# One list for the entry of a causal attention, and other places for exponential, transposes and norms in six local layers

## The chip, the cores and the metric

The kernel runs on one Trainium2 chip, on 8 cores, each with its own TensorE (PE), VectorE (DVE), ScalarE (ACT), GpSimd (POOL) and SyncE (SP, here a queue for DMAs). The cores don't talk to each other: each computes 256 of the 2048 output rows. The metric is the device time of the slowest core, in microseconds.

## What is computed

The reference modulates a sequence of 2048 tokens of width 128, runs causal attention with 16 heads of 64 on it, and then six layers of local attention (window 32) with a gated feed-forward block:

```python
mod = (silu(c) @ wmod)                     # sa, ca, ga, sb, cb, gb
h = layernorm(x) * (1 + ca) + sa
x = x + ga * attention(layernorm(h) * gamma + beta)   # RoPE, causal softmax, Wo
h = layernorm(x) * (1 + cb) + sb
for i in range(6):
    h = local_attention(shift_tokens(h)) + h          # l2 norms, rotary, softmax over 64 keys
    h = feed_forward(shift_tokens(h)) + h             # layernorm, W1, a * gelu(gate), W2
x = x + gb * h
```

So two layernorms stand one behind the other ahead of the projections, and each local layer has one.

## The kernel before

**Causal attention.** Tokens lie in the free dimension, 128 channels in the partitions, in four chunks of 512 (NCH = 4; "chunk NCH" in the code means the queries, which come from chunk 3). ENTRY1 (line 66) lists the eight norms, as (0, chunk) for the first layernorm and (1, chunk) for the second; four of the second kind are mixed in between those of the first. A norm is: centring by a matmul (`centre`, line 544), a square on ACT (`squares`, 442), the variance by a matmul (`variance`, 551), logarithm and exponential on ACT (`deviation`, 449 and 451), and a product on DVE (760) that writes xn; the second norm of a chunk then has an `affine` on ACT (457) with gamma and beta. Ahead of them ACT takes the exponential of c, DVE makes silu, PE the six modulation columns (558) and their mean (561); one semaphore, small_in, counts the loads of c, wmod, gamma and beta, all issued by SP, and everything waits for all four.

After the eighth norm a loop of five turns begins, in the order NCH, 3, 0, 1, 2: `project` is four matmuls (586) into a PSUM slot; DVE multiplies them with the cosines and sines (773, four products) and subtracts (780), POOL adds the other half (`rotate`, 397), ACT rounds the result to the high part (`round_high`, 477), DVE subtracts that for the low part (`split`, 787), and PE and ACT make the values (597, 502). DMAs copy high and low rows into the operands of head 0: the queries and the low rows from SP (338 to 354), the first half of the keys from ACT's queue (482), the second half at the end from SP (360). `roped` has two buffers. Then come eight maxima (PE 617, DVE 792), the row of maxima (630, 512) and the scores (644, 645), exponentials (494) and sums, 16 heads of 16 key blocks, in an order that `attention_steps` writes out by hand and all engines walk in step; the copies for heads 1 to 15 are issued by SP (370 to 377), two heads ahead.

`keep_busy` (570) are matmuls without use on PE: 12 ahead of each projection from the third on, 50 and 4 ahead of the maxima, 20 ahead of the row.

**Local layers.** `layers_steps` (line 929) writes one list for all engines: 50 items (blocks of up to 96 queries for 8 heads), each with five places. At a place stand the item's own steps, and then `fill` adds pieces of the projections of later phases (`project`, `squares`, `rescale`) and one piece of the feed-forward block. Before:

```python
elif place == 1:
    if weighed < j - 1:
        weigh()
    steps.append(("exp", j))
elif place == 2 and turned < j:
    turn(0)
elif place == 3:
    steps.append(("divide", j))
    if turned < j:
        turn(1)
```

Item j is: PE scores (1412, 1421) and values (1395); DVE maximum (1574) and difference (1578); ACT exponential (1293); DVE sum (1584) and reciprocal (1588), POOL division (1256): the step `divide`. One item later PE transposes in two halves (`turn`, 1438) that share a PSUM bank, each copied by ACT (1318); two items later PE weighs (1451) and ACT copies (1310). Where nothing stands between the two turns, ten fillers do (`idle`, 1353).

The norm of the feed-forward block: mean (1477), difference on DVE into the SBUF tile center (1605), square on ACT, variance on PE (1486), logarithm from PSUM and exponential into the SBUF tile rstd_l (1331, 1333), after the logarithm the PSUM bank is free; then DVE multiplies center and rstd_l (1614) and applies gain and bias (1624). `ffn_pieces` (line 921) has ten pieces: mean, variance, normalise, three gates, gelu, product, an empty one, down.

Of the kernel before, what the change touches and what calls it, by code (L numbers as in the profile page):

```python
# [18 lines left out]
P = 128  # L19
# [46 lines left out]
ENTRY1 = [(0, 3), (0, 0), (0, 1), (1, 3), (0, 2), (1, 0), (1, 1), (1, 2)]  # L66
# [25 lines left out]

def attention_steps():
# [3 lines left out]
    for before, c in zip([None] + ORDER1, ORDER1 + [None]):  # L97
        steps += [("project", 0, c)] if c is not None else []
        steps += [("split", 0, before)] if before is not None else []
        steps += [("values", 0, before)] if before in range(NCH) else []  # L100
    steps += [("max", 0, i, k) for k in range(2) for i in range(QB)] + [("row", 0)]
# [74 lines left out]
def causal_attention(nc, io, keep):  # L176

    with ExitStack() as ctx:
# [53 lines left out]
        rstd = [pt[:, PT_BUFFERS - 2 + i, :] for i in range(2)]  # L232

        small_in, ident_in, const_in, pads_in, pads_ready, wv_in, wo_in = (sem(n) for n in ("small_in", "ident_in", "const_in", "pads_in", "pads_ready", "wv_in", "wo_in"))
# [4 lines left out]
        identb_ready = sem("identb_ready")  # L239
        centring_ready, centred, squared, var_full, rstd_ready, normed, xn_ready = (  # L240
            sem(n) for n in ("centring_ready", "centred", "squared1", "var_full", "rstd_ready1", "normed1", "xn_ready1"))
        slot_full = sem("slot_full")

        emptied = {k: sem(f"emptied_{k}") for k in SLOT_KINDS}
        roped_ready, half_ready, high_ready, low_ready = sem("roped_ready"), sem("half_ready"), sem("high_ready"), sem("low_ready")
# [10 lines left out]
        def count_through(kind, n):  # L256

            return sum(s[0] == kind for s in SLOT_STEPS[:n + 1])
# [29 lines left out]
        def centre_bank(e):  # L288
            return ps[:, (6, 7, 4, 3)[e % 4], :]

        def variance_bank(e):
            return ps[:, (5, 2)[e % 2], :]
# [8 lines left out]

        def split_tiles(c):
            return (qhigh, qlow, slice(0, CH)) if c == NCH else (khigh, klow, chunk(c))

        @block.sync
        def _(sp):
            sp.dma_start(ident[:], io["ident"]).then_inc(ident_in, 16)
            sp.dma_start(ccol[:, 0:1], io["c"].rearrange("a p -> p a")).then_inc(small_in, 16)
            first, *rest = [c for ln, c in ENTRY1 if not ln]
            sp.dma_start(xraw[first], io["xT"][:, chunk(first)]).then_inc(x_in[first], 16)  # L310
            sp.dma_start(wmod, io["wmod"]).then_inc(small_in, 16)
            for c in rest:
                sp.dma_start(xraw[c], io["xT"][:, chunk(c)]).then_inc(x_in[c], 16)
            sp.dma_start(cols[:, 0:1], io["gamma"].rearrange("(p a) -> p a", a=1)).then_inc(small_in, 16)
            sp.dma_start(cols[:, 1:2], io["beta"].rearrange("(p a) -> p a", a=1)).then_inc(small_in, 16)
# [1494 lines left out]
```

## Time and profile before

| | before |
|---|---|
| device time, three runs | 1070.52 us median (1069.13 to 1070.77) |
| the profiled execution | 1070.69 us, its span 1068.9 us on core 0 |
| spans of the cores | 1058.0 to 1068.9 us |
| PE, DVE, ACT, POOL busy in the span | 92%, 73%, 48%, 44% |

Shares are averages over stages: the entry (to about 74 us), the 16 heads (to some 540), the local layers. The page's busy share of PE includes its fillers. A wait of an engine costs time only where that engine is the one that paces the stage.

### The profile page before, as it was taken

Reading aid. Unit: us, or ns where it says so; the run is one execution under the profiler, and the core shown is the slowest. Engines: PE = TensorE matmul, PEld = TensorE weight load, DVE = VectorE, ACT = ScalarE, POOL = GpSimd, SP = SyncE. Lnnn points to the kernel's source line nnn. Section 1 sums busy time; section 2 is a strip of 40 time slices with the busy share of each in tenths; the row PEclk is TensorE's granted clock in tenths of the full one; section 3 lists DMA queues with packets and bytes.
Section 4 is the critical chain, followed back from the end, with each engine's and each line's share of the span. In section 5 each row is a group of like instructions: output and inputs, shape, how many; then the busy total and the mean of one; then the engine's idle time right before and its main releaser. Section 6 shows DMA issues by size and latency. Waiting matters only on the chain. (4 is left out here: it accounts for less than half of the span.)

```text
span 1068.9 us, 19813 instructions; the slowest of 8 cores (1058.0 to 1068.9 us)
## 1 busy us (share of the span) xinstructions
PE 978.9 (92%) x7220; PEld 652.2 (61%) x7220; DVE 775.7 (73%) x1135; ACT 518.1 (48%) x984; POOL 468.8 (44%) x409
## 2 busy tenths in 40 slices
PE   5779999998999999998898899999999999998997
PEld 2454445444544454456676677677777777777876
DVE  3776986699569957646775788688878877876663
ACT  3524434444534444443544556366665655664542
POOL 4123783378428843646342344333434434432310
PEclk9999999999999999998989999899999999999999
DMA  7147125413531354307000004000400400400000
GB/s 212 35 107 170 33 64 122 91 30 73 120 75 29 75 119 102 52 3 173 1 2 2 1 2 100 2 1 2 100 2 2 100 1 2 100 2 2 1 2 6
DMA packets 85071, 56.51 MB, mean 53 GB/s; under 512 B 57744, under 2 KB 67438, under 8 KB 84078
## 3 DMA queue, kind: packets, MB, share of 16 engines
q1 hardware_dynamic: 84592, 54.72, 22.8%
q8 instruction: 59, 0.97, 0.4%
q10 hardware_dynamic: 384, 0.52, 0.2%
q14 instruction: 36, 0.29, 0.1%
HBM read 23.63 MB, written 0.13 MB: 22 GB/s over the span
## 5 line engine op out<-in xcount | busy, mean ns | idle before, releaser
L494 ACT ACTIVATE pt<-ps 128x460 f32<-128x460 f32 (+3 forms) x256 | 126.9, 519 | 202.5 <-PE ps L645 147.0
L412 POOL TENSOR_TENSOR keysum<-pt,keysum 128x460 f32<-128x460 f32 (+3 forms) x148 | 174.0, 1175 | 104.6 <-ACT pt L494 91.5
L792 DVE TENSOR_REDUCE mpart<-ps 128x1 f32<-128x1024 f32 (+3 forms) x128 | 139.9, 1118 | 59.6 <-PE ps L617 39.9
L1256 POOL TENSOR_TENSOR probs<-probs,rden_l 86x944 f32<-86x944 f32 (+4 forms) x50 | 87.6, 1751 | 207.5 <-DVE rden_l L1588 207.5
L1247 POOL TENSOR_TENSOR rot<-parts 128x344 f32<-128x344 f32 (+6 forms) x96 | 89.5, 937 | 142.4 <-DVE parts L1557 142.2
L644 PE MATMUL ps<-qx,kx 128*128 128x460 f32 (+3 forms) x256 | 119.6, 467 | 14.1 <-ACT pt L494 9.8
L663 PE MATMUL ps<-pt,vv 128*64 128x460 f32 (+3 forms) x512 | 110.5, 543 | 0.0
L1421 PE MATMUL ps<-qk 32*86 32x118 f32 (+4 forms) x1600 | 103.5, 267 | 4.7
L1421 PEld LDWEIGHTS ps<-qk 32*86 32x86 f32 (+4 forms) x1600 | 82.7, 148 | 32.9 <-issue 17.9
L644 PEld LDWEIGHTS ps<-qx,kx 128*128 128x128 f32 x256 | 48.9, 191 | 76.4 <-issue 62.0
L1376 PE MATMUL ps<-xa,shared_a 128*128 128x204 f32 (+13 forms) x384 | 81.8, 345 | 12.1 <-DVE parts L1557 4.9
L645 PE MATMUL ps<-qm,km 128*128 128x460 f32 (+3 forms) x256 | 91.9, 359 | 0.0
L1299 ACT ACTIVATE vb<-ps 118x512 f32<-118x512 f32 (+4 forms) x50 | 29.9, 597 | 121.2 <-PE ps L1395 121.1
L1386 PE MATMUL ps<-square,headones 128*128 128x204 f32 (+13 forms) x384 | 82.3, 338 | 3.7 <-ACT square L1273 2.2
L1376 PEld LDWEIGHTS ps<-xa,shared_a 128*128 128x128 f32 x384 | 62.7, 196 | 26.8 <-issue 11.7
L811 DVE TENSOR_TENSOR keysum<-pt,keysum 128x460 f32<-128x460 f32 (+2 forms) x76 | 66.9, 880 | 8.8 <-ACT pt L494 7.5
L1386 PEld LDWEIGHTS ps<-square,headones 128*128 128x128 f32 x384 | 62.2, 191 | 14.3 <-ACT square L1273 11.2
L1557 DVE TENSOR_TENSOR parts<-ps,shared_b 128x344 f32<-128x344 f32 (+7 forms) x96 | 49.1, 560 | 28.7 <-ACT square L1273 23.7
L1574 DVE TENSOR_REDUCE negmax<-ps 86x8 f32<-86x944 f32 (+4 forms) x50 | 54.9, 1098 | 20.7 <-PE ps L1421 20.6
L1565 DVE SCALAR_TENSOR_TENSOR qk<-rnorm,rot 128x344 f32<-128x344 f32 (+6 forms) x96 | 69.1, 748 | 0.2 <-DVE xb L1539 0.2
L617 PE MATMUL ps<-kx,qx 64*128 64x512 f32 x128 | 60.6, 488 | 7.8 <-DVE parts L773 3.8
L1273 ACT ACTIVATE square<-ps 128x344 f32<-128x344 f32 (+6 forms) x96 | 46.1, 480 | 32.4 <-PE ps L1376 31.8
(170 smaller groups left out, 1911.2 us busy)
## 6 DMA issues: line engine op xcount, KB each, us to landing
kx<-shared_a SPq DMA_DIRECT2D x48, 128.0 KB, 2.4
km<-shared_a SPq DMA_DIRECT2D x48, 128.0 KB, 2.4
kx<-shared_b SPq DMA_DIRECT2D x24, 256.0 KB, 3.4
shared_a<-in_Wqkv SPq DMA_DIRECT2D x24, 256.0 KB, 6.3
qx<-shared_c SPq DMA_DIRECT2D x64, 64.0 KB, 2.0
wv_l<-in_Wqkv SPq DMA_DIRECT2D x6, 512.0 KB, 6.0
wo_l<-in_Wo SPq DMA_DIRECT2D x6, 512.0 KB, 5.7
qm<-shared_c SPq DMA_DIRECT2D x32, 64.0 KB, 2.8
```

Source lines behind the costliest of these rows:

```text
L412: nc.gpsimd.tensor_tensor(out, new, old, ALU.mult if first else ALU.add).then_inc(summed[False], 1)
L494: nc.scalar.activation(pt[:, (KB * n + kb) % PT_BUFFERS, q], score_bank(x)[:, q], ACT.Exp, scale=DH ** -0.5).then_inc(pt_ready, 1)
L644: nc.tensor.matmul(bank[:, q0:CH], kx[u][:, keys], qx[u][:, q0:CH], start=True, stop=False)
L645: mm = nc.tensor.matmul(bank[:, q0:CH], km[u][:, keys], qm[u][:, q0:CH], start=False, stop=not own)
L663: nc.tensor.matmul(out_bank(h)[DH * half:DH * half + DH, q], vv[:, b, h % GROUP, :], pt[:, (KB * h + b) % PT_BUFFERS, q], start=b < 2, sto ...
L792: nc.vector.tensor_reduce(mpart[:, h % 2, i, k:k + 1], slot(n)[:, 0:k1 - k0], AX.X, ALU.max)\
L1247: nc.gpsimd.tensor_tensor(rot[:, u, :, 0:cols], parts[:, u, 0, :, 0:cols], parts[:, u, 1, ::-1, 0:cols], ALU.add).then_inc(added, 1)
L1256: nc.gpsimd.tensor_tensor(buf, buf, rden[0:queries, j % 2, :].unsqueeze(2) .to_broadcast([queries, HEADS_AT_ONCE, keys]), ALU.mult).then_i ...
L1376: mm = nc.tensor.matmul(halves(use)[:, f, :], wqk[:, l % 2, i % 2 * 2 + f, quad:quad + P], xa[l % 2][:, c0:c0 + cols], start=True, stop=True)
L1386: mm = nc.tensor.matmul(side(n["side"])[:, 0:cols], headones[:], square[:, tile_no(p, i) % TILE_BUFFERS, f, 0:cols], start=f == 0, stop=f ...
L1421: mm = nc.tensor.matmul(banks[0:queries, r, b, d, 0:keys], qk[row:row + HALF, p % PHASE_BUFFERS, 2 * d, f, q0:q0 + queries], qk[row:row + ...
L1565: nc.vector.scalar_tensor_tensor(out=qk[:, p % PHASE_BUFFERS, i, :, 0:cols], in0=rnorm[:, tile_no(p, i) % TILE_BUFFERS, 0:cols].unsqueeze( ...
```

## The change

In the entry the eight norms, the modulation and the five projections become one hand-written list, ENTRY_ORDER, in place of a norm loop and then a projection loop. All four first norms come ahead of the second ones, projections start while later norms run, the low parts of the five chunks go from DVE to POOL, rotations wait for two of the four products, `roped` has a tile for each turn (in pt and keysum), the values go to banks 6 and 7, c, wmod, gamma and beta are loaded from ACT's queue with semaphores of their own, all key copies of head 0 are issued by SP, and fillers on zeros stand ahead of the first matmul. In the local layers the exponential goes behind the first turn, `divide` behind the second, gelu into the piece of the last gate, and the norm's exponential is written into the PSUM bank of the variance, which is then held until xn is ready.

```diff
-ENTRY1 = [(0, 3), (0, 0), (0, 1), (1, 3), (0, 2), (1, 0), (1, 1), (1, 2)]
+ENTRY1 = [(ln, c) for ln in range(2) for c in (3, 0, 1, 2)]
+RSTD_BUFFERS = 4
+CENTRE_BANKS, CENTRE_AFTER = (6, 7, 4, 3, 6, 7, 4, 6), {4: 0, 5: 1, 6: 2, 7: 4}
+VARIANCE_BANKS, VARIANCE_AFTER = (5, 2, 5, 2, 5, 5, 5, 5), {2: 0, 3: 1, 4: 2, 5: 4, 6: 5, 7: 6}
...
+ENTRY_ORDER = [("centre", 0), ("square", 0), ("variance", 0), ("centre", 1), ("square", 1), ("deviation", 0), ("modulate",), ("variance", 1),
+               ("centre", 2), ("square", 2), ("shift",), ("deviation", 1), ("norm", 0), ("centre", 3), ("variance", 2), ("square", 3),
...
+               ("square", 5), ("deviation", 4), ("norm", 3), ("norm", 4), ("centre", 6), ("variance", 5), ("square", 6), ("affine", 4), ("deviation", 5),
+               ("norm", 5), ("centre", 7), ("project", 0, NCH), ("variance", 6), ("square", 7), ("affine", 5), ("deviation", 6),
+               ("project", 0, 3), ("norm", 6), ("variance", 7), ("affine", 6), ("deviation", 7), ("high", 0, NCH),
+               ("project", 0, 0), ("norm", 7), ("low", 0, NCH), ("affine", 7), ("high", 0, 3), ("project", 0, 1), ("high", 0, 0),
+               ("low", 0, 3), ("project", 0, 2), ("first_values", 3), ("high", 0, 1), ("low", 0, 0), ("first_values", 0), ("max", 0, 0, 0), ("max", 0, 1, 0),
+               ("high", 0, 2), ("low", 0, 1), ("low", 0, 2), ("first_values", 1), ("max", 0, 2, 0), ("max", 0, 3, 0), ("first_values", 2),
+               *(("max", 0, i, 1) for i in range(QB)), ("row", 0)]
...
@@ SyncE, n == 0
+                    for t, c in enumerate(ORDER1):
+                        sp.wait_ge(high_ready, t + 1)
...
+                        if t >= 2:
+                            sp.wait_ge(low_ready, t - 1)
+                            copy_low(b, rows, ORDER1[t - 2])
+                    for t in range(CHUNKS - 2, CHUNKS):
+                        sp.wait_ge(low_ready, t + 1)
+                        copy_low(b, rows, ORDER1[t])
@@ GpSimd
+                if g == 0:
+                    gp.wait_ge(crossed_ready, t + 1)
...
+            def low_part(g, c):
+                high, low, at = split_tiles(c)
+                gp.wait_ge(high_ready, turn_of(g, c) + 1)
+                nc.gpsimd.tensor_tensor(low[:, :, at], roped_tile(g, c), high[:, :, at], ALU.subtract).then_inc(low_ready, 1)
@@ ScalarE
+            nc.scalar.dma_start(ccol[:, 0:1], io["c"].rearrange("a p -> p a")).then_inc(c_in, 16)
+            nc.scalar.dma_start(wmod, io["wmod"]).then_inc(wmod_in, 16)
...
             nc.scalar.preload_act_table_set(EXP_LN)
-            act.wait_ge(small_in, 64)
+            act.wait_ge(c_in, 16)
@@ TensorE
+            pe.wait_ge(zeros_ready, 1)
+            fill_zeros(44)
             pe.wait_ge(centring_ready, 1)
...
-                    keep_busy(50 if (i, k) == (0, 0) else 4)
+                    keep_busy({(0, 0): 16, (2, 0): 0, (0, 1): 0}.get((i, k), 8))
@@ VectorE, project
+                products = [(0, 0, cosT), (1, 1, sinT), (2, 1, cosT), (3, 0, sinT)]
+                for k, f, table in products[2:] + products[:2] if g == 0 else products:
                     ins = nc.vector.tensor_tensor(parts[:, k, :], slot(n)[:, f * CH:(f + 1) * CH], table[:, at], ALU.mult)
+                    if g == 0 and k == 3:
+                        ins.then_inc(crossed_ready, 1)
@@ local layers, the list
     return [[("mean", l, s)], [("variance", l, s)], [("normalise", l, s)],
-            *([("gate", l, s, m)] for m in range(len(HID_TILES))), [("gelu", l, s)], [("product", l, s)], [], [("down", l, s)]]
+            [("gate", l, s, 0)], [], [("gate", l, s, 1)], [("gate", l, s, 2), ("gelu", l, s)], [("product", l, s)], [], [("down", l, s)]]
...
-            elif place == 1:
-                if weighed < j - 1:
-                    weigh()
+            elif place == 1 and weighed < j - 1:
+                weigh()
+            elif place == 2:
+                if turned < j:
+                    turn(0)
                 steps.append(("exp", j))
-            elif place == 2 and turned < j:
-                turn(0)
-            elif place == 3:
+            elif place == 3 and turned < j:
+                turn(1)
+            elif place == 4:
                 steps.append(("divide", j))
-                if turned < j:
-                    turn(1)
@@ local layers, ScalarE, variance
-                    nc.scalar.activation(rstd[:, 0:w], rstd[:, 0:w], ACT.Exp, scale=-0.5).then_inc(rstd_ready, 1)
+                    nc.scalar.activation(side(use)[:, 0:w], rstd[:, 0:w], ACT.Exp, scale=-0.5).then_inc(rstd_ready, 1)
@@ local layers, VectorE, normalise
-                    nc.vector.tensor_tensor(center[:, 0:w], center[:, 0:w], rstd[:, 0:w], ALU.mult).then_inc(normed, 1)
+                    scaled = side(use)[:, 0:w]
+                    nc.vector.tensor_tensor(scaled, center[:, 0:w], scaled, ALU.mult).then_inc(normed, 1)
...
-                    nc.vector.tensor_scalar(xn[:, 0:w], center[:, 0:w], ffcols[:, l % 2, 0:1], ffcols[:, l % 2, 1:2],
-                                            ALU.mult, ALU.add).then_inc(xn_ready, 1)
+                    nc.vector.tensor_scalar(xn[:, 0:w], scaled, ffcols[:, l % 2, 0:1], ffcols[:, l % 2, 1:2],
+                                            ALU.mult, ALU.add).then_inc(side_free[use % 2], 1)
```

## Rows read from the trace of the kernel before

**Rows 1.** Spans of the cores and mean granted TensorE clock: the slowest core
```profile
core 0: 1068.9 us, clock 0.980
```

**Rows 2.** Busy time by stretch: length, PE, PEld, DVE, ACT, POOL, PEclk, DMA, GB/s
```profile
0.00:36.10 36.10, 22.83 (x50) 10.49 (x50) 13.43 (x37) 18.06 (x29) 11.12 (x10) 1.00 0.59 162
36.10:64.00 27.90, 21.37 (x136) 14.86 (x136) 25.83 (x32) 9.87 (x10) 8.75 (x5) 0.94 0.19 45
...
74.40:545.00 470.60, 436.06 (x2221) 237.76 (x2222) 340.36 (x407) 203.65 (x381) 266.98 (x227) 0.98 0.35 78
545.00:1066.00 521.00, 490.64 (x4744) 384.35 (x4742) 387.01 (x652) 285.61 (x563) 181.93 (x167) 0.98 0.10 22
```

**Rows 3.** Timeline of the entry: start, us, engine, line, tiles, idle before
```profile
6.48 2.04 PE L544 MATMUL ps<-x1T,centring 128*128 128x512 f32 x2 [6.48 <-DMA x1T<-in_xT]
...
11.80 0.20 ACT L434 ACTIVATE ccol<-ccol 128x1 f32<-128x1 f32 x1 [9.78 <-DMA cols<-in_beta]
...
27.19 0.67 ACT L442 ACTIVATE ots<-ps,cols 128x512 f32<-128x512 f32 x1
27.32 0.75 DVE L760 SCALAR_TENSOR_TENSOR xn<-ps,cols,pt 128x512 f32<-128x512 f32 x1 [0.98 <-ACT pt L451]
...
29.01 0.80 ACT L457 ACTIVATE xn<-xn,cols 128x512 f32<-128x512 f32 x1
...
36.08 0.68 DVE L773 TENSOR_TENSOR parts<-ps,cosT 128x512 f32<-128x512 f32 x1
```

**Rows 4.** Timeline of the projections, rotation and split of a chunk
```profile
36.31 1.95 PE L586 MATMUL ps<-xn,wqk 128*128 128x512 f32 x4 [1.22 <-DVE xn L760]
...
38.59 0.69 DVE L780 TENSOR_TENSOR roped<-parts 128x512 f32<-128x512 f32 x1
38.73 1.68 POOL L397 TENSOR_TENSOR roped<-parts 128x512 f32<-128x512 f32 x1 [17.47 <-DVE parts L773]
...
50.30 1.06 ACT L477 ACTIVATE shared_a<-roped 128x1024 fp32r<-128x1024 f32 x1 [1.69 <-POOL roped L397]
```

**Rows 5.** Instructions of lines 787, 397 and 1614: count, ns min/median/max
```profile
L787 DVE TENSOR_TENSOR shared_b<-roped,shared_a x16: 1210/2191/2291, 49.1 to 359.7; 128x1024 fp32r<-128x1024 f32 x16
...
L397 POOL TENSOR_TENSOR roped<-parts x20: 1262/1673/1769, 38.7 to 358.5; 128x512 f32<-128x512 f32 x20
...
L1614 DVE TENSOR_TENSOR center<-center,rstd_l x12: 339/1538/1817, 588.1 to 1056.5; 128x172 f32<-128x172 f32 x6, 128x258 f32<-128x258 f32 x1, 128x222 f32<-128x222 f32 x1, 128x188 f32<-128x188 f32 x1
```

**Rows 6.** Timeline from the last maxima of head 0 to head 1's first
```profile
69.88 3.09 DVE L792 TENSOR_REDUCE mpart<-ps 128x1 f32<-128x768 f32 x3
...
71.21 1.14 SPq L370 DMA_DIRECT2D qx<-shared_c  x2
...
74.44 0.45 PE L644 MATMUL ps<-qx,kx 128*128 128x460 f32 x1 [0.77 <-ACT qm L512]
...
78.15 0.70 PE L617 MATMUL ps<-kx,qx 64*128 64x512 f32 x1 [1.27 <-DMA km<-shared_a]
```

**Rows 7.** DMA issues: count, KB of each, median us from issue to landing
```profile
kx<-shared_b SPq DMA_DIRECT2D x32, 64.0 KB, 2.0
```

**Rows 8.** Timeline of one plain item of the local layers
```profile
567.95 0.99 ACT L1293 ACTIVATE probs<-probs 86x944 f32<-86x944 f32 x1
...
569.34 0.51 PE L1438 MATMUL ps<-ident,probs 86*118 86x86 f32 x4 [0.98 <-ACT probsT L1318]
...
570.42 1.76 POOL L1256 TENSOR_TENSOR probs<-probs,rden_l 86x944 f32<-86x944 f32 x1 [4.23 <-DVE rden_l L1588]
...
574.08 0.51 PE L1438 MATMUL ps<-ident,probs 86*118 86x86 f32 x4
```

**Rows 9.** Busy, mean ns and idle by line, of TensorE and VectorE, 545 to 1066
```profile
L1438 PE MATMUL ps<-ident,probs 86*118 86x86 f32 (+4 forms) x384 | 45.5, 240 | 6.2 <-ACT probsT L1318 5.1 <-POOL probs L1256 0.3
...
L1565 DVE SCALAR_TENSOR_TENSOR qk<-rnorm,rot 128x344 f32<-128x344 f32 (+5 forms) x84 | 58.5, 726 | 0.2 <-DVE xb L1539 0.2
L1557 DVE TENSOR_TENSOR parts<-ps,tables 128x344 f32<-128x344 f32 (+7 forms) x96 | 45.5, 524 | 20.2 <-ACT square L1273 12.5 <-PE ps L1376 6.0 <-POOL rot L1247 1.5
```

More of the change, by code:

```diff
@@ L90 @@
 VALUES_AT = [6, 10, 13, 3]
+ENTRY_ORDER = [("centre", 0), ("square", 0), ("variance", 0), ("centre", 1), ("square", 1), ("deviation", 0), ("modulate",), ("variance", 1),
+               ("centre", 2), ("square", 2), ("shift",), ("deviation", 1), ("norm", 0), ("centre", 3), ("variance", 2), ("square", 3),
+               ("deviation", 2), ("norm", 1), ("centre", 4), ("variance", 3), ("square", 4), ("deviation", 3), ("norm", 2), ("centre", 5), ("variance", 4),
+               ("square", 5), ("deviation", 4), ("norm", 3), ("norm", 4), ("centre", 6), ("variance", 5), ("square", 6), ("affine", 4), ("deviation", 5),
[5 more added lines that the diff above has]
+               *(("max", 0, i, 1) for i in range(QB)), ("row", 0)]
 def attention_steps():
     steps = []
[L97 to L101, printed above, removed]
+    steps += ENTRY_ORDER
     steps += [("scores", 0, kb) for kb in range(AHEAD)]
@@ L256, in count_through @@
         def count_through(kind, n):
-            return sum(s[0] == kind for s in SLOT_STEPS[:n + 1])
+            return sum(s[0] == kind for s in SLOT_STEPS[:n + 1]) + (NCH if kind == "values" else 0)
         def wait_slot_free(engine, n):
@@ L361, in _ @@
+                        copy_low(b, rows, c)
                 else:
@@ L458, in affine @@
                         .then_inc(xn_ready, 1)
-            squares(0)
-            for e in range(len(ENTRY1)):
-                if e + 1 < len(ENTRY1):
-                    squares(e + 1)
-                deviation(e)
-                if e:
-                    affine(e - 1)
-            affine(len(ENTRY1) - 1)
             def round_high(g, c):
@@ L532, in _ @@
                     values(*args)
+                elif kind in ("square", "deviation", "affine", "first_values"):
+                    {"first_values": first_values, "square": squares, "deviation": deviation, "affine": affine}[kind](*args)
         @block.tensor
@@ L565, in _, with modulate, shift @@
-            variance(len(ENTRY1) - 1)
+            def modulate():
+                pe.wait_ge(wmod_in, 16)
+                pe.wait_ge(modded, 1)
+                for j in range(NMOD):
+                    mm = nc.tensor.matmul(ps[:, 0, j:j + 1], wmod[:, j * DIM:(j + 1) * DIM], ccol[:, 4:5], start=True, stop=True)
+                mm.then_inc(modded, 1)
+            def shift():
+                pe.wait_ge(mod_taken, 1)
+                nc.tensor.matmul(ps[:, 1, 0:1], means[:], modc[:, SA:SA + 1], start=True, stop=True).then_inc(modded, 1)
```

229 lines of the change are left out of this document (123 added, 106 removed).

## The prediction

> **What bounds the kernel now.** I read the core spans first, then the busy time by stage, then the timeline of the first 79 us, then one plain item of the local layers and TensorE's waits there. The profiled execution took 1070.69 us around a span of 1068.9 us on core 0 [rows 1], so 1.8 us lie outside the span; it is 0.2 us above the median of the three runs, 1070.52. The sum below is made against 1070.7. The busy table shows three regimes [rows 2]. Up to 36.1 us TensorE is busy 22.8 of 36.1 us and ScalarE 18.1; from 36.1 to 64.0 VectorE is busy 25.8 of 27.9; from 74.4 on TensorE is busy 436 of 471 us and 491 of 521 us. So a microsecond won ahead of the first scores is won in full, since the long TensorE stretch just starts earlier, and in the local layers only TensorE's true waits can be won: about 30 us in all, fillers aside.
>
> In the entry [rows 3] the first centring is done at 8.5 us, but ScalarE's first instruction waits 9.8 us for the beta load and ends at 12.0, and the modulation and its shift stand on TensorE ahead of the second chunk's centring. After that ScalarE sets the pace, with 1.82 us from a square, through logarithm and exponential, to an affine that takes 0.8. The first RoPE product on VectorE starts at 36.08. Then each of five chunks costs VectorE four products (2.5 us), a difference (0.69) and a low part (2.19 in the median) [rows 4, 5], until the maxima end at 73.0, the first score starts at 74.44, and head 1's maxima stall to 78.15 on their key copies [rows 6].
>
> **Entry, up to the first product.** Chain of the new list: x lands at 6.5 as now; the first centring took 2.04 [rows 3] on a TensorE that had done nothing before; behind 44 fillers I take half, an estimate, so the first square can start at about 7.5 instead of 11.9. ScalarE then has, ahead of the first affine, seven squares and five pairs of logarithm and exponential. Of the 1.82 us of a chunk [rows 3] the square is 0.67 less some 0.1 of overlap; that is 7 x 0.57 + 5 x 1.25 = 10.2 us. I add 4 us for the first two chunks, where nothing overlaps and the modulation and shift (one TensorE trip and one VectorE trip each) stand between. The affine starts at 21.7, ends at 22.5, the projection takes 1.95 [rows 4], hand-overs 1.0: first product at 25.5 against 36.08, a gain of 10.6. The moved DMAs count: c, wmod, gamma and beta leave SP's queue for ScalarE's, four issues ahead of its table load, and all are done before x lands; wmod now competes with x, and if x comes 1 to 3 us later the whole chain does (kept for the range). The 44 and 10 zero matmuls and the earlier memsets lie in time when TensorE and VectorE have nothing (their first real work is at 6.5 and behind the modulation).
>
> **From the first product to the first score.** VectorE loses five low parts (1.21 to 2.29 each, the more the more POOL runs beside them [rows 5]) and needs 3.2 us a chunk. In order: chunk NCH from 25.5, chunk 3 from 28.7, norm 6 (0.75 [rows 3]) to 32.6, chunk 0, norm 7, chunk 1 from 36.4. The rounding of NCH stands on ScalarE behind affine 6 and deviation 7, so behind norm 6: 32.6 + 0.8 + 1.25 + 1.06 [rows 3, 4] = 35.7. From there POOL is the chain: five low parts of 1024 columns and two rotations in between. No row has a low part on POOL. Its rotation of 512 columns takes 1.26 at best, 1.67 in the median, 1.77 at most [rows 5], so 1024 cost 2.5 to 3.5. I take 3.0, since VectorE still has some two-input work from SBUF (the five differences), which is what lengthens the rotation at 38.73 [rows 4]. 35.7 + 5 x 3.0 + 2 x 1.55 = 53.8. Then SP issues two copies of low rows (0.6 apart) that land in 2.0 [rows 7]: 53.8 + 0.6 + 2.0 + 0.2 = 56.6 for the first score. The maxima come sooner: last rounding at 45.9, its key copies in at 48.5, four maxima of 1.1 to 53.0, plus the 1.5 us that lie between last maximum and first score now [rows 6]: 54.5, so they hide behind POOL. Gain at the first score: 74.4 - 56.6 = 17.8. Bounds by the price of a low part: 54.5 (2.5, then the maxima decide) and 59.2 (3.5), that is 19.9 and 15.2. The other moved pieces cost nothing there: gates on VectorE after the maxima, under the wait for the low parts; values in banks 6 and 7, between maxima; the masks' copy behind norm 6, off the chain.
>
> The Trainium skill has a rule that speaks against this step: GPSIMD Engine Reference, section 3.1, has a two-input elementwise operation at about twice VectorE's time. The trace agrees: 1.26 for 512 columns against 1.21 for 1024 [rows 5]. By that page's 4497 ns for 2048 columns a low part would be 2.25 us, an estimate, and the first score would stand at 54.5, where the maxima decide.
>
> **What is late next: SP.** Head 1's copies were issued from 71.21 and the stall ended 6.9 us later, at 78.15, 3.7 us after the first score [rows 6]. Now they follow the last low copy and a weight load: 53.8 + 1.2 + 0.6 = 55.6, landed at 62.5, 5.9 us after the first score. TensorE reaches them at the same place, so the stall grows by 2.2 us. Behind it wait head 0's own later scores on TensorE, so it is paid in full.
>
> **Local layers: exponential and turns.** In a plain item the exponential (0.99) stands on ScalarE ahead of the copy of the first transposes, and TensorE waits 0.98 for that copy [rows 8]. With the exponential behind it the copy can start when the transposes end. Over the stage TensorE waits 5.1 us in nine places for these copies [rows 9]. I take 4.7 of it. Bound above 8 (the other waits on VectorE's products shrink too), below -3 (next paragraph). The denominator sum goes one fill piece later; it is covered by 1.9 us between POOL's division (ends 572.18) and the next transposes (574.08) [rows 8]. Without that cover each item pays the overrun.
>
> **Local layers: norm in PSUM, gelu.** The SBUF product of the norm takes 0.34 to 1.82 us, median 1.54 [rows 5]; from PSUM about 0.4, an estimate from its undisturbed row. It saves some 1.1 x 12 = 13 us of VectorE, but gates' TensorE work comes after values anyway; I count 0.3 us for all of it. The Trainium skill (SBUF: State Buffer, section "Who interferes with whom") says that a VectorE instruction with two SBUF inputs blocks against a GpSimd read; the 1.54 beside POOL against 0.34 agrees. Gelu one place earlier: its table load still waits for the turn copy, and product keeps its place: nothing.
>
> **Sum.** 1070.7 - 17.8 + 2.2 - 4.7 - 0.3 = 1050.1 us.
>
> **Rivals.** (a) POOL or the loads pace the entry harder than priced: low parts at 3.5 or more with rotations waiting behind them, or x late by 3 us because of wmod. For: POOL's rotations reach 1.77; against: x and wmod together are small beside what has landed by 12 us. Entry gain 11 instead of 17.8: 1057. (b) More than forecast: the exponential's place also removes the waits for VectorE's products, and TensorE, with fewer gaps, keeps its clock (core 0 had a mean of 0.980 [rows 1]); by rows 2 the stretch from 36.1 to 64 alone had 0.94. 4 us of waits and 5 us of clock: 1041. (c) The local order does not do what it says: ScalarE's copy still comes late, or the later sum eats the gain, -4.7 becomes +3: 1058. (d) The slow side: POOL's division becomes the bound of the local layers. The sum of denominators stands behind one more piece (two products of 0.52 and a rescale of 0.73 [rows 9]) and the exponential behind a copy of 0.4 (the 568.94 to 569.34 of [rows 8]): 2.1 us later against a cover of 1.9. Over 47 items an overrun of 0.33 us eats the whole entry gain of 15.6; at 0.5 the time is 1070.7 - 15.6 + 23.5 = 1078.6. Against it: in items with such pieces TensorE has more to do before the next transposes too, and it waits only 0.3 us for POOL in the whole stage [rows 9].
>
> **How the numbers follow.** Forecast (1044 to 1055) 0.58, (a) 0.16, (b) 0.12, (c) 0.10, (d) 0.04. About 0.2% is what a measurement of this kernel can tell from no change. Only (d) and the far end of (a) with (c) reach no gain: faster 0.94, same 0.02, slower 0.04. The range 1041 to 1060 takes in the price of the low parts, the forecast, and most of (a) to (c).
>
> **What would show it.** Right: first RoPE product near 25.5, first score near 56.6 ended by a copy of low rows, POOL gapless from the first low part, TensorE's wait for the probability copies below 1 us in all, norm product near 0.4 us. Wrong: first score ended by the maxima or by a load, head 1's stall above 4 us, TensorE waiting for POOL's divisions, or a first centring that starts late.

## The result and the profile after

The changed kernel takes 1034.1 us in the median of its undisturbed runs (1034.07 to 1034.86); one further run, in which one die was slowed, is left out, here and in every comparison below. Against the kernel before the ratio is 0.9659, 95% interval 0.9640 to 0.9677: 36 us faster. The forecast was 1050.1 in a range of 1041 to 1060. The sign was right, the size wrong by 16 us, and the time lies outside the range. The profiled execution took 1034.07 us around a span of 1032.3 us on core 5.

The core spans of the changed kernel:

```profile
core: us from the first to the last instruction, mean granted TensorE clock
...
core 4: 1022.4 us, clock 0.994
core 5: 1032.3 us, clock 0.985
...
die 0 (median of its cores): 1027.1 us, clock 0.993
die 1 (median of its cores): 1028.4 us, clock 0.989
```

The slowest core is another one than before [rows 1], so I compare the same core, or all eight. Four marks on TensorE cut each core's span: the first score of head 0, the last output product of the causal stage, the first projection of local layer 0, and the end. The start times of the lines in question (644, 686, 1376 before; 695, 737, 1433 after), read on all eight cores, give these means in us:

```
                                    before   after    gain
up to the first score               75.85    62.64    13.2   (before 74.3 to 77.7, after 60.0 to 66.1)
first score to last output product 399.6    399.3      0.3
hand-over to the local layers       15.1     10.9      4.2
local layers to the end            574.5    554.4     20.2
span                              1065.1   1027.2     37.9
```

More than half of the gain lies in the local stage, where the forecast had 5.0 us of 20.6. The windows of core 5 (busy time of each engine, then the granted clock), the last two stretches cut at the same marks, first after, then before:

```profile
core 5: us, PE busy (x) PEld busy (x) DVE busy (x) ACT busy (x) POOL busy (x), PEclk, DMA share, GB/s
...
465.40:476.30 10.90, 9.48 (x128) 7.63 (x127) 5.11 (x17) 3.13 (x4) 8.93 (x14) 1.00 0.78 197
476.30:1032.30 556.00, 528.54 (x5142) 415.80 (x5142) 406.30 (x701) 309.46 (x610) 210.71 (x187) 0.99 0.12 25
```

```profile
474.40:489.40 15.00, 9.44 (x128) 7.60 (x126) 9.23 (x17) 3.16 (x4) 12.49 (x14) 0.92 0.71 171
489.40:1062.00 572.60, 535.52 (x5142) 419.15 (x5142) 423.25 (x701) 310.27 (x610) 205.55 (x186) 0.99 0.11 24
```

Of the 16.6 us that this core gained in the last stage, 9.6 were TensorE's idle time and 7.0 its busy time, at the same number of instructions (5142). VectorE's fell by 17 us in it: the norm's twelve products take 342 ns in the median where those of [rows 5], on core 0, took 1538.

**The entry.** Timeline of the changed kernel on core 5, where x came late, and on core 4, where it did not:

```profile
9.70 2.05 PE L575 MATMUL ps<-x1T,centring 128*128 128x512 f32 x2 [4.11 <-DMA x1T<-in_xT]
29.96 0.69 DVE L824 TENSOR_TENSOR parts<-ps,cosT 128x512 f32<-128x512 f32 x1
...
51.38 4.67 POOL L430 TENSOR_TENSOR shared_b<-keysum,shared_a 128x1024 fp32r<-128x1024 f32 x2
...
65.10 0.59 ACT L541 ACTIVATE qm<-ps 1x512 fp32r<-1x512 f32 x1 [4.66 <-PE ps L679]
...
65.83 0.45 PE L695 MATMUL ps<-qx,kx 128*128 128x460 f32 x1
...
68.19 0.49 PE L653 MATMUL ps<-kx,qx 64*128 64x512 f32 x1
```

```profile
6.33 1.10 PE L575 MATMUL ps<-x1T,centring 128*128 128x512 f32 x2 [0.40 <-DMA x1T<-in_xT]
...
24.25 0.69 DVE L824 TENSOR_TENSOR parts<-ps,cosT 128x512 f32<-128x512 f32 x1
...
42.80 0.69 DVE L831 TENSOR_TENSOR keysum<-parts 128x512 f32<-128x512 f32 x1
...
45.18 1.02 ACT L532 ACTIVATE vv<-ps 128x1024 f32<-128x1024 f32 x1 [1.20 <-PE ps L669]
...
45.67 4.68 POOL L430 TENSOR_TENSOR shared_b<-keysum,shared_a 128x1024 fp32r<-128x1024 f32 x2
46.10 1.05 ACT L509 ACTIVATE shared_a<-keysum 128x1024 fp32r<-128x1024 f32 x1
...
53.46 0.50 PE L653 MATMUL ps<-kx,qx 64*128 64x512 f32 x1
...
59.97 0.45 PE L695 MATMUL ps<-qx,kx 128*128 128x460 f32 x1
```

Three things are to be seen. First, x lands between 6.3 and 10.3 us, by core, and now everything hangs on it: the first score follows the first centring by 53.2 to 56.1 us on every core. Before it was 6.1 to 8.8, and a late x cost nothing, since ScalarE waited for beta until 11.8 anyway [rows 3]. Second, the first product on VectorE starts at 24.3 to 30.3 (forecast 25.5), but from there to the first score it is 35.3 to 35.9 us on each core, not 31.1. Third, POOL's last low part ends 9.6 to 9.8 us ahead of the first score on cores 4 and 5; the score waits for maxima, maximum column and row, not for low rows. Head 1's maxima follow 2.4 to 2.8 us behind it, with waits of 0.35 us at most (before: 3.6 to 3.9 us behind it on five cores, 2.4 on three).

### The profile page after: what moved, and what is told of

The parts are those of the page before. It is cut to its first block and busy times, and to the rows that moved or that the text cites. A ratio compares the mean times of both kernels' runs of the same rounds, so it can differ in the third digit from the quotient of the medians.

```text
span 1032.3 us, 19831 instructions; the slowest of 8 cores (1022.4 to 1032.3 us)
## 1 busy us (share of the span) xinstructions
PE 966.9 (94%) x7224; PEld 645.9 (63%) x7224; DVE 745.0 (72%) x1131; ACT 517.1 (50%) x984; POOL 481.5 (47%) x414
## 5 line engine op out<-in xcount | busy, mean ns | idle before, releaser
L1313 POOL TENSOR_TENSOR probs<-probs,rden_l 86x944 f32<-86x944 f32 (+4 forms) x50 | 90.2, 1804 | 178.2 <-DVE rden_l L1645 178.2
L695 PE MATMUL ps<-qx,kx 128*128 128x460 f32 (+3 forms) x256 | 119.0, 465 | 13.2 <-ACT pt L521 9.7
L1433 PE MATMUL ps<-xa,shared_a 128*128 128x204 f32 (+13 forms) x384 | 79.4, 338 | 5.8 <-DVE parts L1614 4.3
L1375 ACT ACTIVATE probsT<-ps 118x344 f32<-118x344 f32 (+4 forms) x100 | 43.8, 438 | 47.0 <-PE ps L1495 46.9
L653 PE MATMUL ps<-kx,qx 64*128 64x512 f32 x128 | 60.4, 485 | 5.9 <-DVE parts L824 3.8
```

The costliest lines, as they stand in the source:

```text
L695: nc.tensor.matmul(bank[:, q0:CH], kx[u][:, keys], qx[u][:, q0:CH], start=True, stop=False)
L1313: nc.gpsimd.tensor_tensor(buf, buf, rden[0:queries, j % 2, :].unsqueeze(2) .to_broadcast([queries, HEADS_AT_ONCE, keys]), ALU.mult).then_i ...
L1433: mm = nc.tensor.matmul(halves(use)[:, f, :], wqk[:, l % 2, i % 2 * 2 + f, quad:quad + P], xa[l % 2][:, c0:c0 + cols], start=True, stop=True)
```

## Experiments: the local edits, one by one

Each of these is the kernel before with one part of the change; times are against the kernel before. Beside the ratio I use a second measure, since the clock disturbs the first: the local list has 50 items, and the distance from one item's first values product to the next's is the same on all cores to some hundredths of a microsecond, unless the granted clock falls. For each of the 49 distances I take the shortest of the eight cores; their sum is the **undisturbed sum** (good to some 0.1 us). What a core has above it is its excess. The sum is free of the clock only where, in each item, at least one core kept the upper clock; in three runs none did in some items, and it is said there.

**l_all**: order, norm and gelu edits, old entry.

> The kernel before with all three local edits (order, norm in PSUM, gelu pieces) and the old causal entry. Theory A (from the two traces: over the eight cores the stage behind the first score, hand-over and local layers, got 24.6 us shorter in the mean, the stage up to the first score 13.2): 1046, so a gain of 22 to 26. Theory B (the prediction on record: local edits 5.0, the entry the rest, the clock drops a matter of chance): 1065.

**l_order**: the places of exponential, turns and sums alone (the last hunk of the diff).

> The kernel before with only the order of exponential, turns and sum of denominators changed. Theory A (order takes away the waits for the copies of the probabilities, 5.8 to 1.9 us on core 5, and with them the clock drops in the plain items of the first layers): 1057 to 1060, a gain of 11 to 14. Theory B (the prediction's step): 4.7 us, 1066. Theory C (norm carries the local gain): under 3 us.

**l_norm**: the product into PSUM alone.

> The kernel before with only the norm's product in PSUM. Theory A (from the hand-over: 4.1 us of wait and about 1.9 us of a cold projection behind it go, plus 0.2 to 0.4 for each of the other norms): 1062 to 1064, a gain of 7 to 9. Theory B (the prediction's step): 0.3 us, 1070. Theory C: it carries the whole local gain, 1050.

**l_gelu**: `ffn_pieces` alone.

> The kernel before with only the pieces of the feed-forward moved (gelu one piece earlier, an empty piece behind the first gate). All theories: waits for hidden rows fall from 2.5 + 1.1 to 1.1 + 0.5 us at most; 1069 to 1071. If it takes more than 2 us off, both theories leave something out.

Measured, with those that follow:

```
               ratio to before, 95%        gain us   undisturbed sum   excess over the cores
before         1                             -          518.8          0.4 to 8.0
l_order        0.9895 (0.9866 to 0.9924)   11.2         512.3          0.3 to 3.3
l_norm         0.9914 (0.9888 to 0.9939)    9.2         517.0          1.7 to 4.9
l_gelu         0.9994 (0.9973 to 1.0014)    0.6         518.9          1.8 to 6.7
l_all          0.9782 (0.9764 to 0.9799)   23.3         504.7          0.2 to 1.8
l_on           0.9857 (0.9783 to 0.9931)   15.3         510.2          0.2 to 1.7
l_ng           0.9917 (0.9886 to 0.9948)    8.9         516.5          2.5 to 8.5
l_go           0.9833 (0.9792 to 0.9873)   17.9         506.4          0.2 to 2.8
after          0.9659 (0.9640 to 0.9677)   36.5         505.2          0.2 to 3.4
```

(Gain: 1 less the ratio, times 1070.) The local edits are worth 23.3 us together, so the entry has the other 13.2. That agrees with the marks. The theory that the local stage carries most of it holds, and "local edits 5.0 us" falls.

In l_norm item 17 ran below the upper clock on all eight cores (granted clock 0.83 to 0.88) and took 1.3 us more than the shortest of before. So its sum holds 1.3 us of clock, and the norm's own part is 3.1 us, not the 1.8 that the table gives.

**o_exp and o_div**: the order edit split.

```diff
@@ o_exp
-                steps.append(("exp", j))
-            elif place == 2 and turned < j:
-                turn(0)
+            elif place == 2:
+                if turned < j:
+                    turn(0)
+                steps.append(("exp", j))
@@ o_div
-            elif place == 3:
-                steps.append(("divide", j))
-                if turned < j:
-                    turn(1)
+            elif place == 3 and turned < j:
+                turn(1)
+            elif place == 4:
+                steps.append(("divide", j))
```

> The kernel before with only the exponential moved behind the first turn; the sum of denominators and its division stay in their place. Theory A (all of the order's 11 us comes from ScalarE's copy of the transposes standing ahead of the exponential): 1058 to 1061. Theory B (half of it comes from the later sum, which lets VectorE make the next projection's products first): 1063 to 1066.

> The kernel before with only the sum of denominators and its division moved one piece later, the exponential in its old place. Theory A: 1068 to 1071, little gained. Theory B: 1063 to 1066, with TensorE's wait for VectorE's products down from 5.0 us. Theory C (rival d of the prediction, division late): slower, 1072 or more, with TensorE waiting for POOL's division.

o_exp: 0.9871 (0.9847 to 0.9894), undisturbed sum 512.4. o_div: its fastest time was 1073.2 beside 1069.2 of the kernel before, no ratio can be given, and nothing was gained. o_div's trace shows two effects that cancel: item 43 takes 1.1 us less than before, and items 2 and 3 take 4.4 us more on all eight cores, with TensorE's wait for the copy in item 2 at 2.2 us in place of 0.8 (core 0 of o_div, core 1 of before) and a granted clock of 0.74 to 0.90 (undisturbed sum 522.2). So the exponential's place has the whole of the order's own 6.4 us, and the later division nets to nothing beside it: from o_exp to l_order items 43 and 47 lose 1.5 us and items 1, 2 and 16 gain 1.3. In the plain items of [rows 8] it is exact: 6.79 us before, 5.80 with the edit, the 0.99 of the exponential.

**Where the rest of order's 11.2 us is: the clock.** Windows around items 16 and 17, before on core 5, before on core 3, l_order on core 2:

```profile
core 5: us, PE busy (x) PEld busy (x) DVE busy (x) ACT busy (x) POOL busy (x), PEclk, DMA share, GB/s
...
668.30:675.90 7.60, 6.17 (x73) 4.25 (x71) 4.06 (x6) 2.74 (x5) 4.94 (x4) 0.92 0.01 2
675.90:688.30 12.40, 11.89 (x94) 8.71 (x92) 6.46 (x10) 3.93 (x8) 2.05 (x2) 0.77 0.00 1
```

```profile
667.20:674.20 7.00, 5.57 (x72) 3.80 (x70) 4.02 (x6) 2.74 (x5) 4.94 (x4) 1.00 0.00 0
674.20:684.10 9.90, 9.40 (x94) 7.06 (x92) 6.46 (x9) 4.05 (x8) 2.04 (x2) 1.00 0.01 2
```

```profile
660.00:666.00 6.00, 5.42 (x71) 3.81 (x70) 3.68 (x5) 2.61 (x5) 3.94 (x4) 1.00 0.01 3
666.00:676.00 10.00, 9.50 (x93) 7.10 (x92) 6.68 (x11) 3.92 (x8) 3.31 (x4) 1.00 0.00 1
```

Before, TensorE is busy 5.6 of 7.0 us in item 16 on core 3, and there the clock stays at its upper level (2.4 GHz); on seven of the eight cores it falls, item 17 runs partly at the lower one (0.77 in the mean on core 5, where the lower level, 1.2 GHz, is 0.5), and items 16 and 17 take 2.9 to 3.1 us more than on core 3. With the order edit TensorE is busy 5.4 of 6.0, and on none of the eight cores of l_order, nor of l_all and the changed kernel, do these items lengthen. Over all runs the two items take 1 us or more above their length at the upper clock on 38 of 48 cores where the exponential stands ahead (before 7, o_div 7, l_norm 8, l_cast 8, l_ng 6, l_gelu 2), and on 1 of 80 where it stands behind (l_go). That the gap is what costs the clock rests on this count; l_gelu, which has the same gap and kept the clock on six cores, shows that the gap alone doesn't decide it. The excess of all items falls from 5.6 us in the mean over the cores to 1.8 in l_order. The spans of l_order also hold 2.4 us in the mean that its edit did not bring, from the hand-over of three cores (next run).

**l_cast**: why the norm's edit is worth 9.2 us. Norm in SBUF as before, one wait added ahead of POOL's cast of the masks.

```diff
             gp.wait_ge(maskq_in, 16)
+            gp.wait_ge(xa_ready, 1)
             nc.gpsimd.tensor_copy(maskqb[:], ...
```

> The kernel before with one wait added: POOL's 4.02 us cast of the local masks starts only when VectorE's two writes of the padded x are done. Norm stays in SBUF. Theory A (the 5.16 us of those two writes are a collision with POOL's cast; from PSUM they took 1.57): the writes take 1 to 2 us, the first local projections start 3.5 to 4.5 us earlier and run warm, 1064 to 1066, some 5 of the 9 us that the norm's edit brought. Theory B (the writes are slow by themselves or by the loads): writes stay at 5, 1070 or later.

0.9920 (0.9903 to 0.9937), 8.5 us, where theory A had some 5. The hand-over on core 5, timeline: before, l_cast, after.

```profile
482.69 1.20 DVE L1614 TENSOR_TENSOR parts<-parts 128x480 f32<-128x480 f32 x1 [3.19 <-ACT parts L1333]
483.92 5.16 DVE L1618 TENSOR_SCALAR xa<-parts,gates 64x480 f32<-64x480 f32 x2
...
484.80 4.02 POOL L1233 CAST maskqb<-probs 96x4608 bf16<-96x4608 f32 x1
...
489.44 3.99 PE L1376 MATMUL ps<-xa,shared_a 128*128 128x258 f32 x8 [4.43 <-issue]
```

```profile
483.25 1.33 DVE L1619 TENSOR_SCALAR xa<-parts,gates 64x480 f32<-64x480 f32 x2
...
484.94 2.09 PE L1377 MATMUL ps<-xa,shared_a 128*128 128x258 f32 x8 [0.60 <-issue]
484.97 4.02 POOL L1234 CAST maskqb<-probs 96x4608 bf16<-96x4608 f32 x1 [0.79 <-DVE xa L1540]
```

```profile
474.40 1.57 DVE L1676 TENSOR_SCALAR xa<-ps,gates 64x480 f32<-64x480 f32 x2
475.27 4.03 POOL L1290 CAST maskqb<-probs 96x4608 bf16<-96x4608 f32 x1
...
476.32 2.08 PE L1433 MATMUL ps<-xa,shared_a 128*128 128x258 f32 x8 [0.28 <-issue]
```

Two writes of 64x480 take 5.16 us while POOL casts, 1.33 when it doesn't, and 1.57 beside the cast when they read PSUM. Their end moves by 3.8 us, TensorE's wait falls from 4.43 to 0.60 us, and the first eight projections run in 2.09 us in place of 3.99: at a granted clock of 1.00 behind an idle 0.60 us, at 0.50 behind an idle 4.43. That is 5.7 us of one collision, on every core alike. The Trainium skill (SBUF: State Buffer, section "Who interferes with whom") has it that when a VectorE instruction in a two-port mode and a GpSimd instruction meet, the one that issues first holds the shared ports for its whole length and the other is blocked fully. The trace agrees on the blocking: the second write took 4.36 us and ended 0.27 behind POOL's cast; its record starts 0.08 us ahead of the cast's, so it leaves open which issued first.

Three cores of l_order, where the norm is as before, show the same without an edit at this place. On core 0:

```profile
484.88 0.66 DVE L1614 TENSOR_TENSOR parts<-parts 128x480 f32<-128x480 f32 x1 [3.18 <-ACT parts L1333]
485.57 1.60 DVE L1618 TENSOR_SCALAR xa<-parts,gates 64x480 f32<-64x480 f32 x2
...
487.27 4.02 POOL L1233 CAST maskqb<-probs 96x4608 bf16<-96x4608 f32 x1
```

There the product ahead of the writes takes 0.66 us in place of 1.20 and one of POOL's products beside it 1.20 in place of 0.69; both writes are done 0.10 us before the cast starts, and the hand-over takes 10.96 us in place of 15.06. It goes so on three cores in l_order and l_gelu, on one in l_go and o_div, on none in before and o_exp: a race, which none of these edits touches. VectorE's product and POOL's start within 0.02 us of each other on cores 0 and 1 of l_order, and on core 1 the collision took place.

What the 9.2 us of the norm's edit are, in the mean over the cores: 6.3 up to the first item (4.2 hand-over, 2.2 from the first projection to the first item), and 4.4 in the items, of which 3.1 are the norm's own and the rest clock; the other stages took 0.7 more, so the spans fell by 10.0. In l_cast it is 6.0 up to the first item and nothing in the items: items 6, 16 and 17 ran at 0.65 to 0.95 of the clock on all eight cores and took 2.9 us more than the shortest of before (sum 521.8). Its spans fell by 6.8 in the mean. Why the time of the slowest core fell by 8.5 is not shown.

**l_on, l_ng and l_go**: the edits in pairs, to find 5.9 us. Alone the three take 6.4 + 1.8 + 0.0 = 8.2 us off the undisturbed sum, together 14.1. (With the norm at 3.1, as above, alone 9.5 and 4.6 to find.)

> The kernel before with order and norm, feed-forward pieces as before. Open: all three local edits together shorten the local items by 14.1 us in the undisturbed sum (shortest time of each item over the cores), order alone by 6.4, norm alone by 1.8, gelu alone by 0.0. Theory A (the 5.9 us on top come from the norm and the feed-forward pieces together: only when the normalised rows come early can the gates be spread): 1050 to 1052, undisturbed sum down by 8 to 9. Theory B (they come from order and norm together): 1047, undisturbed sum down by 13 to 14.

> The kernel before with norm and feed-forward pieces, order as before. Theory A: undisturbed sum of the items down by 6 to 8 (1.8 + 0.0 alone), 1053 to 1056. Theory B: down by 2, 1060 to 1062.

> The kernel before with order and feed-forward pieces, norm as before. Open: where the 5.9 us come from that all three local edits have over order and norm (undisturbed sum 504.7 against 510.2), while the pieces alone gave 0.0 and beside the norm 0.5. Theory A (the pieces save 0.3 to 0.9 in eight items, 8, 9, 13, 19, 23, 27, 31, 35, and put as much into items 12, 18, 22, 26, 30, 34, where the exponential still stands ahead of the copy of the first transposes; the order edit alone frees them): undisturbed sum 506.5 to 507.5, 1050 to 1053. Theory B (it takes all three): undisturbed sum near 512, 1056 to 1059.

l_on came out as theory A says (510.2, 8.6 off), l_ng as theory B says (516.5, 2.3 off), so neither holds: no pair with the norm has the 5.9 us. l_go gives 506.4, 12.4 off: the feed-forward pieces are worth 6.0 us once the exponential stands behind the turn, and nothing before. (Beside the norm alone they cost 0.8, if the norm's own part is 3.1. With 6.4, 3.1 and 6.0 the three would have 15.5, so norm and pieces overlap by some 1.4.) The items show how: alone (l_gelu) the pieces shorten items 9, 19, 27 and 35 by 0.6 to 0.9 us each and 8, 13, 23, 31 and 43 by 0.3 to 0.4, and lengthen items 12, 18, 22, 26, 30 and 34 by 0.5 to 0.7 and 38, 42 and 48 by 0.3 to 0.4. Item 18 in l_ng (core 6), then in l_all (core 2):

```profile
682.72 0.51 PE L1439 MATMUL ps<-ident,probs 86*118 86x86 f32 x4
...
683.19 0.98 ACT L1294 ACTIVATE probs<-probs 86x944 f32<-86x944 f32 x1
684.07 0.44 ACT L1319 ACTIVATE probsT<-ps 118x344 f32<-118x344 f32 x1
...
684.56 0.52 PE L1439 MATMUL ps<-ident,probs 86*118 86x86 f32 x4 [0.55 <-ACT probsT L1319]
```

```profile
677.24 0.51 PE L1439 MATMUL ps<-ident,probs 86*118 86x86 f32 x4
...
677.78 0.46 ACT L1319 ACTIVATE probsT<-ps 118x344 f32<-118x344 f32 x1
678.14 0.98 ACT L1294 ACTIVATE probs<-probs 86x944 f32<-86x944 f32 x1
678.37 0.46 PE L1439 MATMUL ps<-ident,probs 86*118 86x86 f32 x4
```

The pieces take one gate from between the two turns. With the exponential ahead of the copy TensorE then has too little to do until the copy comes: it waits 10.7 us in 17 places in l_ng, against 6.0 in 10 before (core 3) and 1.9 in 7 in l_all. With the copy first the second turn follows the first by 1.13 us in place of 1.84.

## Experiments: the entry

These are the changed kernel with one edit; ratios are again to the kernel before, to be held against 0.9659 (0.9640 to 0.9677).

**e_vlow**: low parts back on VectorE, at the same places in the list.

```diff
-                elif kind == "low":        # POOL
-                    low_part(*args)
...
-                elif kind == "split":      # VectorE
+                elif kind in ("split", "low"):
                     split(*args)
```

> The changed kernel with the five low parts of the entry back on VectorE, in the same list. Theory A (after the change the entry ends by the maxima, 9.6 to 9.8 us behind POOL's last low part, and VectorE is full until its last rope product): VectorE gets five times 1.2 us more, first score 4 to 6 us later, 1038 to 1040. Theory B (the prediction: POOL is the chain, at 2.4 to 2.8 us a part): the first score comes at the same time or earlier, 1032 to 1035.

0.9633 (0.9610 to 0.9656). The first score comes 35.4 to 35.9 us behind the first product on six cores, 36.9 and 37.1 on two: where it was. Theory A fell: VectorE takes two of the low parts (1.22 us each) between its products and three behind them, and still goes from the first product to the last in 19.05 us on core 4, where it took 18.52; the rest fits in its waits for projections and maxima. Theory B is right in that nothing is lost, but for another reason than that POOL was the chain. That the low parts stand on POOL brings nothing that can be seen. The Trainium skill's factor of two for a two-input operation on GpSimd (GPSIMD Engine Reference, section 3.1), which the prediction weighed against this step, holds: 2.36 to 2.83 us against 1.22. Only its place in the sum was wrong.

**e_wmod**: wmod behind x in SP's queue.

```diff
-            nc.scalar.dma_start(wmod, io["wmod"]).then_inc(wmod_in, 16)
...
                 sp.dma_start(xraw[c], io["xT"][:, chunk(c)]).then_inc(x_in[c], 16)
+            sp.dma_start(wmod, io["wmod"]).then_inc(wmod_in, 16)
```

> The changed kernel with the load of wmod (393 KB) behind x in SP's queue in place of ScalarE's queue ahead of it. Theory A (wmod competes with x: the first centring begins at 6.3 to 10.3 us over the cores, and the first score 53.2 to 56.1 us behind it): all cores start near 6.5 to 7.5, the modulation still comes in time, first score 60 to 61.5 on all cores, 1030 to 1032. Theory B (x comes late by other traffic, as at 6.1 to 8.8 before the change too): the spread stays, 1034.

0.9662 (0.9644 to 0.9680), no change. The first centring now starts at 5.4 to 8.1 us (6.3 to 10.3 after), in the mean 6.6 in place of 8.2, so the competition with wmod is real. But the first score stays at 60.4 to 66.4: wmod comes late in its turn. On core 2, timeline:

```profile
5.73 1.51 PE L575 MATMUL ps<-x1T,centring 128*128 128x512 f32 x2
...
13.35 2.69 PE L590 MATMUL ps<-ccol,pt 128*128 128x1 f32 x12 [3.38 <-DMA pt<-in_wmod]
...
17.75 1.91 PE L575 MATMUL ps<-keysum,centring 128*128 128x512 f32 x2
```

TensorE waits 3.38 us for it in its fixed order, the third centring is at 17.75, and the clock is at its lower level again: the twelve modulation products take 2.69 us at a granted clock of 0.51, against 1.40 at 1.00 on core 4 after.

**e_values**: the last value group behind the row, out of the way of the last four maxima.

```diff
-  ("max", 0, 3, 0), ("first_values", 2),
-  *(("max", 0, i, 1) for i in range(QB)), ("row", 0)]
+  ("max", 0, 3, 0),
+  *(("max", 0, i, 1) for i in range(QB)), ("row", 0), ("first_values", 2)]
```

> The changed kernel with the last of the four value products of the entry behind the row of maxima, no longer ahead of the last four maxima. Theory A (the three value groups of 2.0 us between the maxima are what holds the first score 3.4 us behind the forecast on cores where x came in time): the last four maxima start 1 to 2 us sooner, the first score comes 0.5 to 1.5 us earlier. Theory B (keys or the low rows' copies pace it): maxima and first score stay, or the first score comes later by up to 1 us since values now stand ahead of it.

0.9654 (0.9626 to 0.9681). On core 0 the last four maxima begin 27.8 us behind the first product, against 29.2 on core 4 after: 1.4 us sooner, as theory A has it. The first score is not: 35.7 to 37.3 us behind the first product, since the value group now stands on TensorE ahead of it. So this value group costs the same between the maxima and behind the row; what it would be worth behind the first scores was not run.

**best**: the changed kernel without the two parts that seemed to bring nothing, low parts on VectorE and the division at place 3.

> The changed kernel with the two parts taken back that brought nothing: low parts on VectorE, and sum and division of the denominators in their old piece (exponential stays behind the turn). Theory A (both parts are worth nothing): 1030 to 1034, undisturbed sum of the items 504.5 to 506. Theory B (the later division matters together with the feed-forward pieces, as the pieces matter together with the order): sum 507 or more, 1035 or later.

0.9671 (0.9623 to 0.9719), 1033.9 to 1039.3 us: no better than the changed kernel. The undisturbed sum is 505.7, as theory A says, but that is a net: item 43 takes 1.0 us more than in the changed kernel and item 47 0.4, items 1, 2 and 16 1.3 less. And on seven of the eight cores items 43 and 44 take 4.7 to 6.1 us more than on the eighth. Windows of items 43 and 44, best on core 0, l_all on core 2:

```profile
912.30:933.40 21.10, 18.61 (x155) 15.56 (x153) 13.46 (x32) 11.61 (x28) 6.72 (x10) 0.86 0.01 2
933.40:941.50 8.10, 8.01 (x76) 5.72 (x74) 4.25 (x6) 3.48 (x7) 0.60 (x1) 0.74 0.00 0
```

```profile
926.10:943.40 17.30, 15.95 (x157) 13.42 (x153) 14.45 (x31) 11.26 (x28) 6.96 (x9) 1.00 0.01 2
943.40:949.60 6.20, 6.11 (x76) 4.57 (x74) 4.46 (x8) 3.27 (x7) 1.24 (x2) 1.00 0.01 3
```

best and e_vlow differ in the place of the division alone, and in e_vlow these items lengthen on no core; from the first local projection to the end it takes 553.7 us in the mean over the cores, best 557.7. On the one core of best that kept its clock TensorE has one wait of 1.8 us for VectorE's products in item 43, on core 0 of e_vlow two of 0.8 and 0.6. So the later division, worth nothing in the undisturbed sum, kept the clock there, as far as one profiled execution of each can say; the times (intervals 0.9623 to 0.9719 and 0.9610 to 0.9656) don't tell them apart.

## Why the prediction was wrong, by its steps

- **Bound and regimes**: right that the stage behind the first score keeps its length (399.6 to 399.3 us), so the entry's gain was won in full. Wrong that in the local layers only TensorE's waits can be won: 7.0 of core 5's 16.6 us were busy time. The 0.98 that rows 2 grant over the 521 us of the local layers was itself worth some 10 us, an estimate from the clock's two levels, 1 and 0.5; the prediction read the 0.94 of the short stretch as the only loss.
- **Up to the first product**: 25.5 forecast, 24.3 to 30.3 measured. The chain was right where x came in time. "x lands at 6.5" was read from core 0 alone, and it differs by core; the fillers warmed the first centring only where x came before they had long ended (1.10 us on core 4, 2.05 on core 5). This was kept for the range and for rival (a).
- **First product to first score**: 31.1 forecast, 35.3 to 35.9 measured. The low part's price was near (3.0 against 2.4 to 2.8), but POOL was not the chain. The failed term is "the maxima come sooner, 54.5", 29.0 us behind the first product where it was 35.7 (core 4). The last rounding ended 22.9 us behind the first product, not 20.4: its rotated row was complete at 43.5, but in ScalarE's list the copy of a value group stands ahead of it, and that waited for TensorE until 45.18. Then the last four maxima started on TensorE 29.2 us behind the first product, not 23.0, behind four other maxima and two value groups of 2.0 us each, which the prediction took as free (two more stand ahead of the first maximum). e_values bears this out for the maxima, 1.4 us sooner without one of the groups. Net gain at the first score 13.2 in the mean, 8.5 on core 5, where 17.8 was forecast.
- **Head 1's stall, +2.2**: did not come. 2.6 us behind the first score on core 0 in place of 3.7 [rows 6], and the stage kept its length. With the first score late, SP had long issued its copies.
- **Exponential and turns, -4.7**: the wait fell by 3.9 us (5.8 to 1.9 on core 5), near the 4.7. But the edit was worth 11.2. The undisturbed 6.4 exceeds the 5.1 of [rows 9], where the rest of it comes from is open, and the clock came on top, some 4 us. The clock was in the text only as rival (b).
- **Norm, -0.3**: measured 9.2, the largest error. The product's time was right (0.4 forecast, 0.34 measured). The failed step is the count of twelve norms: it left out the thirteenth, at the hand-over, where nothing covers VectorE. The stretch from 477 to 492 us stands in no group of rows. Its chain was two writes that wait for POOL's cast, some 6 us with the projections behind them; the twelve norms brought 3.1 and not 0.3, and the rest was clock.
- **Gelu, nothing**: right alone (0.9994), wrong in this change: 6.0 us. Edits were priced one by one against the trace of before, where the exponential stood in the way.
- **Rivals**: (b) named both causes, waits and clock, at half their size. (c) and (d) did not occur: TensorE waits 1.0 us for POOL's divisions in two places. (a)'s late x did: the first centring starts 1.2 to 3.8 us later than 6.5 on five of the eight cores.

The entry's steps, 15.6 forecast against 13.2, were off by 2.4 us, and that is in part luck: the first score was forecast 4.6 us too early, and the 2.2 us of stall that did not come offset half of it. The local steps, 5.0 against 23.3, were off by 18.3.

## What to carry to other kernels

Read every hand-over between stages as closely as the loop: a 15 us stretch held as much to win as all of the order's visible waits. Price edits of one list together: one that frees a wait can give another its worth. And where TensorE runs close to full, price a gap with the clock that it can take with it; the shortest time of each item over the cores separates the two, where at least one core kept its clock.

## What the runs showed of the hardware

Two VectorE `tensor_scalar` from SBUF to SBUF that met POOL's cast took 3.8 us more than the 1.33 they take without it; with their source in PSUM they took 1.57 beside the same cast. Whether they meet differs by core: in l_order they met on five cores and missed on three, and the hand-over differed by 4.1 us. The clock falls on some cores and not on others in the same items of the same program: items 16 and 17 on seven of eight before, items 43 and 44 on seven of eight in best. It can also fall on all eight (item 17 in l_norm), and then no comparison over the cores shows it. x's landing differed by 4 us between the cores of one execution.
